# Second layer's keys and values inside the first feed-forward, without a meeting of engines; a dummy GpSimd multiplication behind each maximum

**Profile.** The page is one execution under the profiler, slowest core; times in us unless marked ns, Lnnn a source line. Parts: engine busy times, 40 slices in busy tenths (PEclk is TensorE's granted clock), DMA queues, the critical chain, the costliest instruction groups (busy, mean ns, idle before and its releaser), DMA issues.

```text
span 1719.1 us, 39037 instructions
## 1 busy us (share of the span) xinstructions
PE 1413.4 (82%) x12511; PEld 1088.9 (63%) x12511; DVE 1149.3 (67%) x3388; ACT 815.4 (47%) x1792; POOL 427.5 (25%) x749
## 2 busy tenths in 40 slices
PE   4889999987999788999875836588838998988977
PEld 2667777765666557877764615476626776766765
DVE  4768888876666657888874536743336878878861
ACT  1656666654333255666652213332206666666643
POOL 2000000011111133343312356623241223222221
PEclk9999999978999888999987957599959999999999
DMA  8999000000000030000001100131110000000000
GB/s 232 272 123 94 0 0 0 0 1 1 1 0 0 1 114 5 3 3 3 7 4 35 41 26 14 42 103 45 49 31 2 2 0 0 0 0 0 1 2 25
DMA packets 109762, 55.09 MB, mean 32 GB/s; under 512 B 44593, under 2 KB 102578, under 8 KB 109474
## 3 DMA queue, kind: packets, MB, share of 16 engines
q1 hardware_dynamic: 106146, 46.53, 14.4%
q0 software_dynamic: 3520, 7.31, 1.3%
HBM read 27.09 MB, written 26.74 MB: 31 GB/s over the span
## 4 chain that ended last, share of the span: by engine, by line
PE 56%; DVE 23%; issue 9%; POOL 4%; ACT 4%; SPq 2%; POOLq 1%; DVEq 1%; DMA 1%; ACTq 0%
PE bank L1589 47%; PE bank L1593 8%; DVE PTs L2339 4%; DVE negm L2325 2%; DVE VxF L788 2%; DVE Pm L2319 2%; DVE negm L2328 2%; SPq L884 1%; ACT Pm L1427 1%; ACT PTs L1383 1%; DVE st L2117 1%; POOLq L658 1%; ACT Qz L1383 1%; DVE upmax L2227 1%; POOL yn L1320 1%
## 5 line engine op out<-in xcount | busy, mean ns | idle before, releaser
L1427 ACT ACTIVATE Pm<-bank,negm 128x256 f32<-128x256 f32 x528 | 220.8, 470 | 214.6 <-DVE negm L2328 123.9
L1589 PE MATMUL bank<-kT,Qz 64*128 64x256 f32 (+2 forms) x1568 | 308.3, 412 | 15.1 <-ACT Pm L1427 7.0
L1593 PE MATMUL bank<-ident,Pm 128*128 128x128 f32 x1568 | 238.8, 288 | 64.8 <-DVE PTs L2339 61.0
L2339 DVE TENSOR_TENSOR PTs<-bank,PTs 128x512 f16<-128x512 f32 x384 | 251.2, 682 | 39.6 <-ACT PTs L1383 38.9
L1593 PEld LDWEIGHTS bank<-ident,Pm 128*128 128x128 f32 x1568 | 180.9, 146 | 142.6 <-issue 97.8
L1589 PEld LDWEIGHTS bank<-kT,Qz 64*128 64x128 f32 (+1 forms) x1568 | 188.5, 193 | 95.6 <-issue 53.4
L1383 ACT ACTIVATE PTs<-bank 128x512 f16<-128x512 f32 (+1 forms) x388 | 215.5, 590 | 3.3 <-PE bank L1593 3.2
L1589 PEld LDWEIGHTS bank<-VxF,PTs 128*128 128x128 f16 (+1 forms) x4672 | 185.8, 101 | 12.2 <-DVE PTs L2339 3.5
L1589 PE MATMUL bank<-VxF,PTs 128*128 128x65 f16 (+3 forms) x4672 | 189.9, 189 | 2.5 <-DVE PTs L2339 2.4
L1427 ACT ACTIVATE Pm<-Pm,negm 128x256 f32<-128x256 f32 x256 | 109.7, 497 | 117.4 <-DVE negm L2319 88.8
L2328 DVE TENSOR_REDUCE negm<-bank 128x2 f32<-128x512 f32 x136 | 93.6, 688 | 42.3 <-PE bank L1589 38.8
(11 more groups left out here) (313 smaller groups left out, 2203.5 us busy)
## 6 DMA issues: line engine op xcount, KB each, us to landing
token_rows_by_expert<-trash SPq DMA_DIRECT2D x10, 1782.0 KB, 17.7
Qz<-token_rows_by_expert SPq DMA_DIRECT2D x62, 66.0 KB, 1.8
Qz<-expert_rows_by_token SPq DMA_DIRECT2D x12, 256.0 KB, 3.2
R<-in_L_ffn_ew SPq DMA_DIRECT2D x2, 1024.0 KB, 7.2
R<-in_L_ffn_w SPq DMA_DIRECT2D x1, 2048.0 KB, 9.5
R<-in_L_xattn_Wkv SPq DMA_DIRECT2D x2, 768.0 KB, 6.3
R<-in_L_ffn_w SPq DMA_DIRECT2D x1, 1408.0 KB, 12.2
R<-in_L_xattn_Wq SPq DMA_DIRECT2D x2, 512.0 KB, 3.9
```

The lines of the kernel that those rows point to most:

```text
L1427: last = act.activation(masked, masked if A.mask == "full" else bank[k % 2][:, qt * S:(qt + 1) * S], ACT.Exp, bias=negm[:, k % 4, qt:qt + ...
L1589: return pe.matmul(o, l, r, start=start, stop=stop)
L1593: return pe.transpose(o, i, ident[0:n, 0:n])
L2339: dve.tensor_tensor(PTl[:, k % 4, :], bank[2 + k % 2][:, :], PTh[:, k % 4, :], ALU.subtract).then_inc(s.pt[1].sem, 1)
```

**Starting point.**

| what | us |
|---|---|
| time, median of three runs | 1719.86 (1719.3 to 1723.34) |
| the profiled execution's own time | 1720.79 |
| its span in the profile | 1719.1 |
| TensorE busy | 1413.4 (82%) |
| VectorE busy | 1149.3 (67%) |
| ScalarE busy | 815.4 (47%) |
| GpSimd busy | 427.5 (25%) |
| chunks 1 to 4 of the first feed-forward, 417.4 to 583.9: TensorE busy | 165.08 of 166.5 |
| 580 to 600: TensorE busy, granted clock | 10.59 of 20, 0.76 |
| 1000 to 1010: TensorE, GpSimd busy | 0.00, 4.42 of 10 |

**Task.**

```python
x = x + L0_xattn(layernorm(x), ctx)  # 16 heads of 64, masked
x = x + L0_ffn(layernorm(x))         # top 2 of 8 gated experts and a shared one
def L1_xattn(q_tokens, kv_tokens, Wq, Wk, Wv, Wo):   # 16 heads of 8
    q = q_tokens @ Wq.T
    k = kv_tokens @ Wk.T
    v = kv_tokens @ Wv.T
    ...
    attn = softmax(q @ k.T / sqrt(8))
    return (attn @ v) @ Wo.T
def L1_ffn(x, ...):                  # each token to its best expert: gelu(x @ w1[e] + b1[e]) @ w2[e] + b2[e]
...                                  # L2: one head of 128, top 2 of 8 experts; L3: 16 heads of 64, dense feed-forward
```

**Change tried.** The keys and values of the second layer are produced in the first chunk of the first feed-forward, one product behind each of eight up-projections. The meeting of engines behind that feed-forward and the stage that held keys, values and turned rows are gone; the three first query products follow on the loop, waiting for what they read, and GpSimd does the first two head masks, then the last chunk's normalisation, then the other two. The last chunk's rows are turned, and the fourth query product is made, behind the fifth head of the first batch. The 16 pairs of operations that set the ones columns of the values become one pair. Behind the maxima GpSimd multiplies a column of 128 constants into a tile that nobody reads. Cut to the core:

```diff
@@ -210,6 +210,8 @@
         return st
     for i in range(A.nh):
         st += [(kind, k) for kind, k in head_steps(i) if k >= 0 or not first]
+        if first and i == 4:
+            st += [("lastrows", 0), ("q", 3)]
         st += [step for step in NARROW.get(i, []) if kept(step)]
     return st
 
@@ -224,8 +226,6 @@
 
 def att_prologue(A):
 
-    if A.n == 1:
-        return [("q", j) for j in range(4)]
     return [("q", 0), ("q", 1), ("q", 2)] + ([("sn", 0)] if A.null else [])
 
 
@@ -289,6 +289,10 @@
 FILLS = ("q", "k", "v", "sn", "outT", "outN", "wo", "ln", "turns", "choose")
 
 
+NEXT_CONTEXT = {(3, 0): ("k", 0), (3, 1): ("k", 1), (4, 0): ("k", 2), (4, 1): ("k", 3),
+                (5, 1): ("v", 0), (6, 1): ("v", 1), (7, 1): ("v", 2), (8, 1): ("v", 3)}
+
+
 def ffn_schedule(F, first):
     st = []
     if F.k:
@@ -297,6 +301,8 @@
         if e * F.FT < F.U:
             for ft in range(F.FT):
                 st.append(("up", (e, ft)))
+                if F.n == 0 and first and (e, ft) in NEXT_CONTEXT:
+                    st.append(("context", NEXT_CONTEXT[e, ft]))
                 if F.k and e == 0 and ft == 1:
                     st.append(("gate", 1))
                 if F.k and e == 1 and ft == 1:
@@ -731,9 +738,11 @@
             body(B - 1, "last")
             body(B, "epilogue")
 
-        def chunks(eng, F, body):
+        def chunks(eng, F, body, behind_first=None, last=NCH):
             body(0, True)
-            with eng.Fori(1, NCH) as c:
+            if behind_first:
+                behind_first()
+            with eng.Fori(1, last) as c:
                 body(c, False)
 
         att_s = [AttentionSems(c) for c in
@@ -944,7 +953,7 @@
                 for i in range(5):
                     sp.dma_start(xs[n][27 * P * i:27 * P * (i + 1), D:D + 1].bitcast(U32).rearrange("(t p) o -> p (t o)", p=P),
                                  unused[:, 27 * i:27 * i + 27], allow_slow_non_contiguous=True).then_inc(rows_set[n], 16)
-            sp.wait_ge(engines_done["pe"], 2)
+            need(sp, ffn_s[0].y, NCH * FFN[0].E)
             load("b2", b2all, a["L1_ffn_b2"].rearrange("(o e) d -> o (e d)", o=1).to_broadcast([P, 8 * D]))
             load("l2f", n1.rearrange("p (t d) -> p t d", d=D),
                  a["L2_ffn_w1"].rearrange("e f d -> (e f) d").rearrange("(t p) d -> p t d", p=P))
@@ -1072,6 +1081,7 @@
             def largest(n):
                 pool.wait_ge(up_rows, n + 1)
                 pool.partition_all_reduce(uprowall[:, n:n + 1], uprow[:, n:n + 1], P, RMAX).then_inc(up_max, 1)
+                pool.tensor_scalar(poolpad[:, :], neghalf[:, 0:1], 1.0, None, ALU.mult)
 
             def split_inputs(c):
                 v = slice(c * CH, (c + 1) * CH)
@@ -1143,7 +1153,10 @@
                     if A.n == 1 and kinds == "prologue":
 
                         need(pool, s.ring.act, 5)
-                        masks(None, 0)
+                        need(pool, ffn_s[0].y, NCH * FFN[0].E)
+                        masks(None, 0, (0, 4))
+                        last_rows()
+                        masks(None, 0, (8, 12))
                         return
                     if A.null:
                         null_key(b, kinds)
@@ -1360,17 +1374,20 @@
                     pool.memset(On[:, :, 1024:1152], 0.0).then_inc(prep3_zero, 1)
                     routed_by_token(F)
                 if F.n == 0:
-                    chunks(pool, F, body)
+                    chunks(pool, F, body, last=NCH - 1)
                     count[0] = start + 2 * NCH
+                    return lambda: body(NCH - 1, False)
 
             early(ATT[0])
+            last_rows = None
             for n in range(4):
-                attention(ATT[n])
-                feed_forward(FFN[n])
+                attention(ATT[n], last_rows)
+                last_rows = feed_forward(FFN[n])
                 if n < 3:
 
                     early(ATT[n + 1])
-                    boundary(pool, "pool", n + 2)
+                    if n > 0:
+                        boundary(pool, "pool", n + 1)
 
 
         @block.scalar
@@ -1699,15 +1720,13 @@
                 elif A.n:
 
                     f = ffn_s[A.n - 1]
-                    need(pe, f.lne, 0 if A.n - 1 in ROUTED else NCH)
                     if A.n - 1 in ROUTED:
                         nb = n_blocks(FFN[A.n - 1])
                         need(pe, routed_s[A.n - 1].high, nb)
                         need(pe, routed_s[A.n - 1].low, nb)
                     else:
-                        need(pe, f.gle, NCH)
-                        if FFN[A.n - 1].k == 1:
-                            need(pe, f.wte, NCH)
+                        need(pe, f.lne, 1)
+                        need(pe, f.gle, 1)
                 per = BATCH_FILLS.get(A.n, 0)
 
                 def fills_read(b, m):
@@ -1723,6 +1742,10 @@
                             hp = 2 * k + g
                             last = mm(ps[:, g * S:(g + 1) * S], Wq[:, hp * P:(hp + 1) * P], xnT[:, bass.ts(bw, S)])
                     elif kind == "q":
+                        if A.n == 1:
+                            need(pe, ffn_s[0].lne, NCH + (k == NCH - 1))
+                            need(pe, ffn_s[0].gte, NCH)
+                            need(pe, ffn_s[0].gle, NCH)
                         last = mm(ps[:, :], Wq, xnT[:, k * 512:(k + 1) * 512])
                     elif kind == "k" and A.dh == 64:
                         if A.null:
@@ -1867,6 +1892,9 @@
                             last.then_inc(r.rank.sem, 1)
                         elif kind == "rankread":
                             need(pe, routed_s[1].rank_read, b)
+                        elif kind == "lastrows":
+                            fills_read(b, m)
+                            turn_rows(FFN[0], NCH - 1)
                         elif kind in FILLS or kind == "woa":
                             fill(kind, k, b, kinds, m, bank_of(m))
                 if early:
@@ -2078,17 +2107,17 @@
                             for t in range(2):
                                 last = turn(bank[6][:, t * P:(t + 1) * P], yn[:, at + t, :])
                             last.then_inc(s.lnf.sem, 1)
-                chunks(pe, F, body)
+                chunks(pe, F, body, (lambda: early_read(ATT[1])) if F.n == 0 else None)
 
             early(ATT[0])
             for n in range(4):
                 attention(ATT[n])
                 feed_forward(FFN[n])
-                if n < 3:
+                if n in ROUTED:
 
                     early(ATT[n + 1])
                     ffn_end(FFN[n])
-                    boundary(pe, "pe", n + 2)
+                    boundary(pe, "pe", n + 1)
 
 
         @block.vector
@@ -2245,9 +2274,15 @@
                     link(dve.tensor_scalar(oneH[:, :], maskcol[:, :], vscale[:, 3:4], None, ALU.mult))
                     dve.scalar_tensor_tensor(oneL[:, :], maskcol[:, :], vscale[:, 3:4], oneH[:, :],
                                              ALU.mult, ALU.subtract).then_inc(ones_set, 1)
-                elif A.n != 2:
-
-                    for kt in range(2 if A.dh == 64 else 2 * B):
+                elif A.n == 1:
+
+                    high, low = (v[:, 0:2304].rearrange("p (n e) -> p n e", e=9)[:, :, A.dh] for v in (VxH, VxL))
+                    one = vscale[:, A.n:A.n + 1].to_broadcast([P, 256])
+                    link(dve.tensor_copy(high, one))
+                    dve.tensor_tensor(low, one, high, ALU.subtract).then_inc(ones_set, 1)
+                elif A.n == 0:
+
+                    for kt in range(2):
                         one = vscale[:, A.n:A.n + 1].to_broadcast([P, 16])
                         link(dve.tensor_copy(Vheads(A, kt, VxH)[:, :, A.dh], one))
                         last = dve.tensor_tensor(Vheads(A, kt, VxL)[:, :, A.dh], one,
```

More of the change, by code:

```diff
@@ L465, in build @@
         trash = sb("trash", [P, ROW])
+        poolpad = sb("poolpad", [P, 1])
         unused = sb("unused", [P, 135], U32)
@@ L1086, in early, with attention @@
                     first_context(A)
-            def attention(A):
+            def attention(A, last_rows=None):
                 s = att_s[A.n]
@@ L1409, in routed_weights, with attention @@
                         prep_evac(move, kind, k, bank[n % 4]).then_inc(prep[2].act, 1)
-            def attention(A, early=None):
+            def attention(A, early=None, only=None):
                 s = att_s[A.n]
@@ L1416, in body @@
                     for kind, k, m, base in steps(A, b, kinds):
+                        if only and (kind, k) != only:
+                            continue
                         if kinds == "early" and A.n != 2 and (kind, k) == ("v", 0):
@@ L1474, in body @@
                             act.sem_inc(s.ring.act.sem, 1)
+                        elif kind == "lastrows":
+                            need(act, ffn_s[0].lnf, NCH + 1)
+                            ffn_ln_evac(FFN[0], move, NCH - 1).then_inc(ffn_s[0].lne.sem, 1)
                         elif kind == "rows":
```

(32 more changed lines are left out.)

**Forecast.** TensorE bounds the first feed-forward where keys and values go; latency bounds the stretch from there to the second layer. From 1719.9 us, 13.4 us for the move and 18.4 us for the dummies gave 1688 us, range 1679 to 1702 us.

**Outcome.** The kernel now needs 1.8% less time.

| what | before | after |
|---|---|---|
| time, median (us) | 1721.6 (1719.3 to 1724.64, four runs) | 1691.36 (1687.73 to 1694.09, four runs) |
| ratio after / before, 95% interval | | 0.9824 [0.9808, 0.984] |
| span in the profile | 1719.1 | 1686.0 |
| TensorE, VectorE, GpSimd busy | 1413.4, 1149.3, 427.5 | 1397.7, 1145.0, 431.0 |

The kernel is 30 us (1.8%) faster; the forecast was 1688 us. (The forecast started from the median of three runs of the kernel before, 1719.9 us; with the fourth it is 1721.6 us.)

A forecast was written before the change was run, and what follows sets the result against it.

The forecast's parts named there:

- The stage behind the loop: Between first feed-forward and second layer's scores: 29.5 us of serial work, of which dropping it gains 13.4 us.
- from queries to scores: Second layer's start: queries follow the last down-projection at once, and 6.6 us to the scores remain.
- keys and values in a full TensorE: First feed-forward's first chunk: keys (3.8 us) and values (4.2 us) cost their full length, adding 8 us.
- the last rows and the fourth query product: Inside the second layer's attention: turning the last rows and making the fourth query adds about 1.5 us.
- The late first arithmetic behind a maximum: GpSimd's first arithmetic behind a maximum starts late with nothing awaited; dummies pay this earlier, gaining 18.4 us in three places.
- First layer: First layer's late GpSimd start: it stood 7.38 us, TensorE lost 5.16 us; dummy gains 5.2 us.
- Second layer's tail: Late GpSimd start like the third layer's; delay hidden behind the maximum but for perhaps 1 us; gain 6.2 us.
- Third layer's tail: First GpSimd operation starts 7.3 us after the statistics, heading a chain where GpSimd is slowest; dummy gains 7 us.
- Second attention: At the fourth maximum, in the second attention, nothing is expected from the dummy.
- The wait ahead of the maximum: Second attention: the wait of some 8 us lies ahead of the fourth maximum and stays.
- strongest rival: Dummy only delays row scatters 7 us twice; keys and values disturb up-projections by twice their length: 1728 us; slower given 0.03.
- The double cost: Rival's claim for the first feed-forward: keys and values disturb the up-projections by twice their length, and second layer's start waits.

The follow-up runs named there:

- the three corrections together: Changed kernel with routed layers' dummies behind the last scatter, second attention's maximum ahead of the fourth mask, fourth query product three heads later: 1669.92 us, ratio 0.9688.

**Why the prediction was right, and where its terms were off.**

The change took the kernel from 1721.6 to 1691.4 us, and the prediction of 1688 us was right in its two causes: serial waits behind the first feed-forward, and late starts of GpSimd, were taken away. They weigh about the same. Moving the second layer's keys and values into the first feed-forward and dropping the stage behind it gave 14 us (1706.2 us with the move alone, against 1720.3 us for the kernel before beside it). The dummy multiplications gave 14 to 15 us (1706.3 us with them alone in the kernel before). That the sum came out within 2 us is in part luck: its terms were off by some 10 us one way and 5 us the other.

**The stage behind the loop.** The prediction set 29.5 us of stage, less 6.6 us from queries to scores, 8 us for keys and values in a full TensorE, and 1.5 us for the last rows and the fourth query product inside the attention: 13.4 us. By the run times it was 14 us; the traces account for 11.7 of it (17.3 us up to the first scores, less 5.6 us behind them).
- From the queries to the scores it took 4.7 us, not 6.6. Three query products took 2.84 us, at a granted clock of 1.00 (2.4 GHz) between 578 and 581 us; the four of before had taken 5.79 us, with a granted clock of 0.50 (1.2 GHz) between 603 and 606 us. The prediction had no term for the clock.
- The keys and values cost what TensorE works on them. From the normalisation at the loop's start to that of the first chunk it took 43.4 us before (415.66 to 459.06) and 50.3 us after (406.01 to 456.32), 6.9 us, and the second chunk 0.5 us more. The prediction had 8.
- The last rows and the fourth query product were the mis-sized term of this sum: from the first scores to the second attention's maximum it took 35.2 us before (610.05 to 645.21) and 40.7 us after (583.12 to 623.85), 5.6 us for the 1.5 us that were set. The product stood right behind the evacuation of what it reads, so TensorE stood 1.59 us, VectorE 3.2 us, and the product took 1.85 us, at a granted clock of 0.50. With the product three heads later it took 1.10 us, and that stretch, from the first mask on, was 3.5 us shorter. The stretch after and before (from and to; length, busy us of TensorE, of its weight loads, of VectorE, ScalarE and GpSimd, with instruction counts; TensorE's granted clock; the DMA engines' share and GB/s):

```profile
583.10:623.90 40.80, 32.12 (x274) 24.68 (x274) 23.87 (x47) 19.45 (x45) 16.76 (x14) 0.88 0.33 101
610.05:645.20 35.15, 27.56 (x268) 21.91 (x268) 23.09 (x46) 18.93 (x44) 11.49 (x7) 0.95 0.31 96
```

- What the stage had cost was mostly serial waiting. With keys and values left in the chunk but the last rows, the meeting and all queries put back behind the loop, the scores started 12.4 us later (TensorE's wait for GpSimd's normalisation in that stage was 8.0 us), and the kernel took 1701.4 us. In the kernel before, one pair of operations for the ones columns instead of 16 gave 5 us by itself (1716.6 us).
- Moving the keys and values was by itself worth next to nothing. From the loop's start to the first scores, one pair for the ones columns took off 4.2 us, moving keys and values as well 0.6 us more, and dropping the stage 12.5 us. The move clears the way for the last step; a kernel without the stage but with keys and values still behind the loop was not run.

**The late first arithmetic behind a maximum.** The prediction said that the first GpSimd arithmetic behind a maximum stands some 7 us with nothing awaited, and that a dummy pays this where GpSimd is idle. That held: in the changed kernel the dummies started 6.8 to 7.3 us behind the maximum, and all three useful operations then started on time. With a copy as the dummy the copy started at once, the delay came back and the kernel took 1707.6 us, so the dummy has to be an operation that itself meets the delay. The sum set 5.2, 6.2 and 7 us; it came out otherwise in each place.
- First layer: 7.7 us, not 5.2. The prediction took TensorE's wait of 5.16 us alone. TensorE also ran slowly behind it: the four groups of matmuls from the turned rows on took 6.1 us before and 3.4 us after, 2.7 us more. The granted clock was 0.50 (1.2 GHz) between 120 and 125 us before and 1.00 (2.4 GHz) after; the engine had been busy only 0.54 of the 5 us ahead of that stretch, against all 5 after the change. Two stretches before the change and, last, the later one after it, in the same columns:

```profile
115.00:120.00 5.00, 0.54 (x5) 0.29 (x3) 1.19 (x8) 2.66 (x6) 1.98 (x4) 0.92 1.23 273
120.00:125.00 5.00, 4.31 (x31) 3.59 (x32) 2.22 (x5) 0.42 (x1) 0.55 (x1) 0.50 1.22 274
...
120.00:125.00 5.00, 4.80 (x49) 3.43 (x47) 4.26 (x14) 3.85 (x8) 0.00 (x0) 1.00 1.21 260
```

- Second layer's tail: 2.3 us, not 6.2. This is the step that failed: GpSimd, so the prediction said, is idle behind the maximum or catches up by the end, so that the delay paid there is hidden but for perhaps 1 us. GpSimd did catch up, but from the maximum to the last scatter it took 21.1 us instead of 16.5, because each block's load waits for the scatter eight blocks back: the load queue stood up to 13.4 us for one scatter (6.1 us before), and TensorE stood 3.6 us for the rows of one load. A queue that catches up is no proof that nothing downstream has run dry meanwhile.
- Third layer's tail: 5.1 us, not 7 (maximum to tail 90.2 us before, 85.1 us after), by the same cause: TensorE stood 1.9 us for a load there. With both dummies moved behind the last scatter the kernel took 1684.8 us, and the two stretches shrank by another 4.8 and 3.4 us.
- Second attention: nothing was set, and the times show nothing; without that dummy the kernel took 1692.2 us. The traces lean to 1 or 2 us: from that maximum to the first scatter of rows it took 36.5 to 38.0 us in five kernels without the multiplication there and 34.8 to 35.6 us in five with it. The wait ahead of the maximum stayed, as the prediction said: 8.4 us before, 8.7 us after. It was no fixed cost, though: with the maximum taken ahead of a mask that waits for later scores, it fell to 1.4 us and the kernel took 1685.2 us.

**The other side.** The prediction's strongest rival had the dummies bring nothing and only delay scatters, and the keys and values cost double, 1728 us. The delay of the scatters is real and cost 6 to 7 us (1684.8 us with the dummies behind them), but the dummies did bring in what the later operations lack. The double cost was not seen: keys and values took 6.9 us more in the first chunk and 0.5 us in the second, and no idle time stands beside them.

Predicted 31.8 us, measured 30.2 us. The last rows took 4 us more than set and the tails gave 6 us less; the first layer, the shorter way to the scores and the keys and values gave back 5 us. That would make 27 us. Of the other 3 us, 1 or 2 may be the second attention's dummy. The rest is no larger than what single runs of one kernel differ by: the last stretch of the first attention, for one, took 50.0 us in the trace before (328.80 to 378.80) and 48.0 us after (321.09 to 369.13), and again 50.0 us in a kernel whose program is that of the changed one up to there.

**What to carry to other kernels.**

Moving work that waits for nothing into a stage in which the engine is full costs that work's length (7.4 us here) and by itself brought nothing. It pays when it allows the serial stage that it leaves to be dropped (12.5 us up to the first scores); and what is left of that stage should not be put down where its consumer follows at once (the fourth query product, 3 us).

A wait is dearer than its idle time if the engine runs at the lower clock behind it: TensorE's 5.2 us of waiting cost 7.7 us. Price it from the trace until the work is at full speed again.

A first-use delay can be paid ahead by a dummy of the same kind of operation, but it is still paid on the engine's queue: put it where the queue has no consumer waiting, not merely where it starts. Here the same dummy was worth 6 to 7 us more behind the last scatter than ahead of it.

Before taking a wait for a maximum as a fixed cost, look at what the engine does ahead of it in program order: moving it ahead of one blocked mask gave 6 to 8 us, and the three corrections together a kernel of 1669.9 us.

**What the runs showed of the hardware.**

Two delays frame `partition_all_reduce` on GpSimd, neither with an instruction that is counted as busy. Ahead of it, when arithmetic ran since the last one, GpSimd stood 5.5 to 6.5 us; behind it, at a dummy TENSOR_SCALAR, 6.8 to 7.8 us. (At the setup's maximum it stood about 9 to 10 us; what else lies in that was not followed.) Copies of a column and of 96 x 256 ran behind a maximum without delay, and so did indirect DMAs. Ahead of the maximum of 77 us only copies had run since the one of the setup, and it started as soon as its rows were there. Both delays stand behind MODIFY_POOL_CONFIG entries in GpSimd's queue: before the change the last ahead of a maximum at 965.8 us, for that of 971.52 us, and after it the first ahead of a dummy at 77.7 us, for that of 85.10 us. The Trainium skill (GPSIMD Engine Reference, Instruction dispatch) says that the first call to a freshly loaded kernel pays about 6 us for loading with no visible instruction. The trace agrees in size for the way to the maximum (5.9 us in the changed kernel, with no instruction in it); that the time goes into loading, no run here shows. The way back to ordinary arithmetic took a microsecond longer, and it was the dearer of the two here.

Runs of one kernel spread by 3 to 9 us here (the three corrections together: 1666.0 to 1675.3; the kernel before, beside them: 1719.1 to 1726.1). Differences under 3 us between kernels were therefore read from stretches of the traces.
